# Turning the attention output back to token rows: a product with every 32nd block's first nine identity columns in place of a full transpose

## What was changed

`back` is four products with a moving operand of 36 columns, the identity read at columns 0 to 8 of every 32, where it was four transposes of 128 columns. The stationary operand, the copied block of 128 by 128, is the same. The useful 144 columns now lie side by side in bank 7, and `normal` reads them at a step of 9 in place of 32.

```diff
             def normal(n, par, sent):
                 dve.wait_ge(o4_ps, n + 1)
-                o4 = ps[:, 7, :].rearrange("p (h c) -> p h c", c=32)
+                o4 = ps[:, 7, 0:H * VW].rearrange("p (h c) -> p h c", c=VW)
                 V.reciprocal(rec[par][:, :], o4[:, :, HD]).then_inc(rec_done, 1)
...
+            sums_and_rows = ident[:, :].rearrange("p (j c) -> p j c", c=32)[:, :, 0:VW]
+
             def back(n, par):
 
                 pe.wait_ge(ot_copied, n + 1)
                 pe.wait_ge(o_norm, n)
                 for j in range(4):
-                    ins = turn(ps[:, 7, j * P:(j + 1) * P], OTs[par][:, j, :], ident[:, :])
+                    ins = mm(ps[:, 7, j * 4 * VW:(j + 1) * 4 * VW], OTs[par][:, j, :], sums_and_rows, start=True, stop=True)
                 ins.then_inc(o4_ps, 1)
```

## What the kernel has to compute

```python
scores = einsum('bhqd,bhkd->bhqk', qt, kt) / sqrt(8)
attn   = softmax(scores, axis=-1)
out_h  = expmap0(einsum('bhqk,bhkd->bhqd', attn, vt))   # vt: values, 8 a head
```

## Baseline

| | before |
|---|---|
| times, us | 490.69, 484.81, 483.07 |
| profiled execution, us | 487.23 |
| its span, us | 485.4 |
| granted TensorE clock, mean of the span | 0.754 |
| granted TensorE clock, 240 to 300 us | 1.00 |
| attention stage, first and last copy of the outputs (L1131) | 233.9 to 298.2 us |
| TensorE busy / weight loads / VectorE / ScalarE busy in 232 to 300 us | 64.36 / 48.39 / 38.97 / 60.24 us |

### Profiler output for the unedited kernel

How to read it: one execution, slowest core, us unless ns; L and a number is a source line. 1 busy time by engine, 2 the same in 40 slices (tenths; PEclk the granted TensorE clock), 3 DMA queues, 4 the chain that set the end, 5 groups by cost and what they waited for, 6 DMA issues and landing times.

```text
span 485.4 us, 11473 instructions
## 1 busy us (share of the span) xinstructions
PE 301.7 (62%) x4161; PEld 211.3 (44%) x4161; DVE 321.4 (66%) x1008; ACT 250.7 (52%) x564; POOL 140.4 (29%) x128
## 2 busy tenths in 40 slices
PE   4389799875034656845999996551006597889300
PEld 3155455453013444534667674541003385667300
DVE  0024759999989777785366564299885558584765
ACT  1123233220042777766999994374753464745365
POOL 2000355455422566533000000252002045652400
PEclk9677767555665887775799999695556799899855
DMA  4443820000000011101132221510000000000006
GB/s 110 110 107 86 165 67 1 3 1 1 0 0 24 25 26 34 39 24 38 32 76 68 72 73 52 138 37 0 1 1 0 0 1 1 2 0 1 1 22 151
DMA packets 34604, 19.30 MB, mean 40 GB/s; under 512 B 2976, under 2 KB 33728, under 8 KB 34560
## 3 DMA queue, kind: packets, MB, share of 16 engines
q1 hardware_dynamic: 34560, 18.71, 15.6%
HBM read 12.04 MB, written 6.65 MB: 39 GB/s over the span
## 4 chain that ended last, share of the span: by engine, by line
issue 25%; DVE 22%; PE 22%; POOL 9%; DMA 8%; ACT 6%; SPq 6%; POOLq 1%; DVEq 0%; ACTq 0%
PE ps L1596 4%; DMA Vb<-v_scratch 4%; PE ps L1658 3%; PE ps L1606 2%; ACT X L861 2%; PE ps L1526 2%; PE ps L1421 2%; DMA x_st<-in_x_dram 2%; PE ps L1583 1%; DVE X L1260 1%; POOL QK L699 1%; SPq L496 1%; PE ps L1675 1%; PE ps L1511 1%; DVE HS L1102 1%
## 5 line engine op out<-in xcount | busy, mean ns | idle before, releaser
L733 ACT ACTIVATE hsT<-ps 128x32 f32<-128x32 f32 x128 | 25.2, 197 | 78.4 <-PE ps L1421 78.4
L814 ACT ACTIVATE Pb<-ps 128x1024 f32<-128x1024 f32 x64 | 61.9, 1022 | 5.0 <-PE ps L1583 4.6
L1511 PE MATMUL ps<-ident,UP 128*128 128x128 f32 x64 | 13.7, 355 | 65.6 <-issue 37.2
L1421 PE MATMUL ps<-hsT,wh_sb 128*32 128x32 f32 x1016 | 40.5, 233 | 7.1 <-ACT hsT L733 3.5
L1534 PE MATMUL ps<-wqkv_sb,uT 128*128 128x384 f32 x64 | 30.5, 614 | 21.7 <-ACT uT L756 21.7
L1421 PEld LDWEIGHTS ps<-hsT,wh_sb 128*32 128x32 f32 x1016 | 24.7, 128 | 37.5 <-ACT hsT L733 35.4
L686 POOL TENSOR_TENSOR QK<-QK,ada 128x512 f32 (+1 forms) x8 | 12.2, 1526 | 97.9 <-DVE QK L1233 97.9
L1511 PEld LDWEIGHTS ps<-ident,UP 128*128 128x128 f32 x64 | 9.4, 179 | 70.8 <-issue 47.0
L1596 PE MATMUL ps<-Pb,Vb 128*32 128x128 f32 x1024 | 36.3, 285 | 2.8 <-DMA Vb<-v_scratch 2.1
L1131 DVE COPY x_st<-ps 128x512 f32<-128x512 f32 x32 | 22.1, 692 | 21.4 <-PE ps L1596 21.4
L1666 PEld LDWEIGHTS ps<-w_sb,Pb 128*128 128x128 f32 x256 | 31.3, 192 | 6.7 <-issue 6.7
(11 more groups left out here) (253 smaller groups left out, 782.1 us busy)
## 6 DMA issues: line engine op xcount, KB each, us to landing
v_scratch<-Vaug SPq DMA_DIRECT2D x8, 288.0 KB, 3.2
Vb<-v_scratch SPq DMA_DIRECT2D x32, 72.0 KB, 1.9
x_st<-in_x_dram SPq DMA_DIRECT2D x32, 64.0 KB, 2.9
X<-in_x_dram SPq DMA_DIRECT2D x8, 256.0 KB, 5.3
o_scratch<-ob SPq DMA_DIRECT2D x32, 64.0 KB, 1.6
QK<-o_scratch SPq DMA_DIRECT2D x8, 256.0 KB, 4.0
out_dram<-X SPq DMA_DIRECT2D x8, 256.0 KB, 3.0
ada<-ada_scratch SPq DMA_DIRECT2D x4, 384.0 KB, 5.8
```

The lines of the kernel that those rows point to most:

```text
L733: A.activation(hsT[par][:, s * N:(s + 1) * N], ps[:, par, s * N:(s + 1) * N], ACT.Tanh).then_inc(h_ready, 1)
L814: A.activation(Pb[par][:, 2 * hf:2 * hf + 2, :, :].rearrange("p g j q -> p (g j q)"), ps[:, bank:bank + 2, :].rearrange("p g c -> p (g c)" ...
L1421: ins = mm(ps[c:c + 32, par, s * N:(s + 1) * N], wh_sb[:, c:c + 32], rhs, start=False, stop=s == STEPS - 1, skip_group_check=True)
L1511: ins = turn(ps[:, bank, k * P:(k + 1) * P], UP[par][:, k, 0:D], ident[:, :])
```

## Forecast, written ahead of the run

ScalarE was taken to bound the attention stage at 2.07 us a batch; TensorE, rising from 1.95 to 2.33, would then set the pace. The added 0.26 us times 32, 8.3 us, on 484.5 gave 493 us, range 485.5 to 498.

## On the chip

Run time went up by 2.5%.

The kernel after takes 497.09 us (median of 4 runs, 495.27 to 497.99) against 484.48 us before (median of 4): a ratio of 1.0248, 95% interval 1.0202 to 1.0294. The change made the kernel slower.

A forecast was written before the change was run, and what follows sets the result against it.

The forecast's parts named there:

- the turning back: Attention stage, TensorE: eight weight loads in place of four make it 0.78 + 0.20, about 0.97 us a batch against 0.59.
- The likeliest class: Whole kernel: time within 2% of before, chance 0.65, against 0.33 for slower and 0.02 for faster by over 2%.
- ScalarE as the limit before: Attention stage: ScalarE's exponentials, 2.04 us a batch, 2.07 with idle time, set the pace over TensorE's 1.95.
- these waits would fade: Attention stage: occasional waits for values should fade at the slower pace; already included in the 2.07 us a batch.
- The way to the other side: Turning back: 128 moving columns set pair distance, so eight 36-column pairs match four transposes; time stays 484.5 us; no separate chance.

## Review

### Why the prediction was right about the loads and wrong about the limit before

**The cause.** The time rose because turning the attention output back to rows takes 1.01 us of TensorE a batch in place of 0.59. Four transposes were four weight loads of 128 columns; four f32 products are eight, 0.111 us apart, and their moving columns hide behind them. That was forecast (0.97 us for the turning back). Shown by: the products with all 128 identity columns took 1.09 us and the kernel 500.41, so that 92 columns fewer are worth 0.08 us; the narrow products with a stationary operand of 64 columns (half of the query rows left out) had their loads 0.057 us apart and took 0.6 us; in bfloat16, with four loads, the turning back took 0.20 us. With either of the last two the attention stage, from the first to the last copy of its outputs, took 64.6 and 63.6 us, where it took 64.3 before the change and 73.7 after it.

**The forecast of the time.** 493 us were forecast, 497.09 came, near the top of the range of 485.5 to 498. The likeliest class, within 2%, was not the one that came: the ratio is 1.0248 (1.0202 to 1.0294). Two terms of the sum were small. The turning back was put at 0.97 us and measured 1.01, so TensorE needs 2.37 us a batch and not 2.33, and the stage runs 73.7 - 64.3 = 9.4 us longer where 8.3 were forecast. The 0.9 us behind the last copy, where the last batches' turning back has nothing beside it, were left out. The two make 9.4 + 0.9 = 10.3 us, 2.1%, which lies in the interval of the ratio; the 12.6 us between the two medians are 2.3 more than that, and no row places them.

**The step that failed: ScalarE as the limit before.** "ScalarE's exponentials take 1.022 us each, two a batch, so 2.04 us", it began, and it took ScalarE for the limit behind which TensorE had 0.1 us of room. Two things in this were wrong. First, 2.04 us is the length of two records, and the records overlap: the second exponential of a batch starts 0.92 us behind the first, and the row that was read has 61.0 us of busy time for 63 exponentials, 1.94 us a batch, and 4.3 us of idle time, 0.14 a batch, where 2.07 - 2.04 leaves 0.03. Second, ScalarE wasn't the limit: with half of the exponentials left out, ScalarE was busy 1.09 us a batch and the pace was still 2.055 us. The pace before was TensorE's own 1.95 us and, on top of it, its waits: the values of a batch come through two buffers, in a queue behind the store of older outputs, and landed 2.5 to 2.9 us after their issue on the chain. Such a round, from one load over TensorE, VectorE and the store to the next load, took 6.46 us for three batches, against 5.85 us of TensorE's work. Batches without a wait followed one another at TensorE's 1.95 us in the kernel before (scores at 244.99 and at 246.94 us), which 2.04 us of ScalarE wouldn't allow. The sum started from the measured 2.07 us, whatever set it, so it came out near the truth under a wrong name. Where TensorE has more work, a value load has more time, and the waits vanish (three batches are then 7.1 us of TensorE's work, and the round, with 0.42 us more for its one turning back, would be about 6.9, an estimate from these numbers): of the 0.42 us added a batch 0.12 were taken up so, and 0.30 reached the end. The prediction had said that these waits would fade; it hadn't seen that they, and not ScalarE's load, were the room that could be filled.

**What the size of the step shows.** With one block of four by a product, TensorE's own work was 2.11 us, and the time rose by 0.53% (0.26 to 0.81), since some waits for values were still there: the pace was 2.16 us a batch. With four buffers for the values beside it, 2.13. A sharp crossing, where the longer of two limits counts and nothing else, doesn't describe this stage; TensorE's own work and a remainder, which shrinks from 0.12 us a batch at 1.95 over 0.05 at 2.11 to 0.01 at 2.37, does. The remainder is waits for values and, for 0.03 us of it or less, the slower start of the stage.

**The way to the other side** was that the distance from one pair of load and product to the next comes from the 128 moving columns, so that 36 would shorten it. It did not: 0.111 us between loads with 36 columns and with 128.

**What stays open.** The kernel before with four value buffers and all four transposes wasn't tried, so it isn't shown how near the pace would come to TensorE's 1.95 us. ScalarE can't be far behind: with the turning back in bfloat16 TensorE's own work was 1.56 us a batch, and batches without a wait for values still took 1.93. A transpose of fewer columns wasn't tried either.

### What to carry to other kernels

Count weight loads before moving columns: a transpose of f32 data is one load, a product of f32 data two, and with a stationary operand of 128 columns the loads set the time, for both widths of the moving operand tried, 36 and 128. Here 368 moving columns a batch were saved and four loads added, and that made 0.59 us into 1.01. An engine isn't shown to be the limit by being nearly full: if another engine has the same pace by its work and its waits, halve the first one's work and look. And take an engine's work from its busy time or from the distance of starts, not from the length of a record times the count: here that made 2.04 us of 1.94.

### What the runs showed of the hardware that was not expected

- The records of two exponentials of 128x1024, one right behind the other, overlap: each is 1.02 us long and the second starts 0.92 us behind the first, in the kernel after as in the kernel before.
- Of the streaming of a run of f32 products only the end is paid: with 36 in place of 128 moving columns in each of eight, the distance of the loads stayed at 0.111 us and the whole became 0.08 us shorter (1.09 to 1.01).
- The load of an f32 operand goes with its width (0.057 us from load to load for 64 columns, 0.111 for 128), and in bfloat16 128 columns came 0.02 us apart.
- One block of four turned from a transpose into a product of 128 moving columns made the turning back 0.16 us longer (0.59 to 0.75), all four 0.50 us (0.59 to 1.09), 0.125 each. Why the first costs more wasn't looked into.
